# A transformer block with causal attention: how and when the values are projected, and the order of the first loads

## The edit

- Values are projected with the tokens of `h` as the stationary operand: one projection gives 128 tokens x 512 features, that is all heads of a quarter of a batch. The four of a batch are done before that batch's groups begin. There are 16 such projections of 12 matmuls, as before. The transposes of the values and their two evacuations on ScalarE are gone; one VectorE instruction adds the bias, spread over all partitions, while it moves the values to SBUF.
- Before the first scores only queries and keys of group 0 and queries of group 1 are projected; all four value projections of batch 0 come in the rounds of group 0. The first queries and keys do their matmuls with the high weights first.
- The query weights are loaded ahead of the modulation weights; the rotary tables come behind these. The high part of the key weights is split between the second and third evacuation of the first normalized input. A small exponential is put ahead of the split of the query weights.
- The normalized input of the next batch is made earlier; the modulation rows, the gates and the load of the output weights (into the tile of the modulation weights) are moved to later rounds.

```diff
-        NORM_AT = {(0, 3): 0, (1, 2): 1, (1, 3): 2, (2, 0): 3}
-        MOD_AT = (0, 2)
+        NORM_AT = {(0, 1): (1, 0), (0, 2): (1, 1), (0, 3): (1, 2), (1, 0): (1, 3)}
+        for nb in range(2, B):
+            m0 = (nb - 1) * G
+            NORM_AT.update({(m0 - 1, 2): (nb, 0), (m0 - 1, 3): (nb, 1), (m0, 0): (nb, 2), (m0, 2): (nb, 3)})
+        MOD_AT = (1, 3)
-        PROJECT = (("k", 1, 0, 9), ("k", 1, 9, 12), ("v", 1, 0, 12), ("q", 2, 0, 12))
+        def projections(m, q):
+            if m == 0:
+                return ((("v", 0, 0, 12), ("v", 1, 0, 12)), (("k", 1, 0, 12), ("v", 2, 0, 12)),
+                        (("v", 3, 0, 12),), (("q", 2, 0, 12),))[q]
+            kind, i, lo, hi = (("k", m + 1, 0, 9), ("k", m + 1, 9, 12), ("v", m + 3, 0, 12), ("q", m + 2, 0, 12))[q]
+            return ((kind, i, lo, hi),) if i < M else ()
...
 # SyncE
+            sp.wait_ge(mod01_loaded[KB - 1], 16)
             for i, table in enumerate(("cos", "sin")):
                 sp.dma_start(rope[i][:], a[table]).then_inc(s["tables_loaded"], 16)
+            sp.dma_start(bv_wide[:], a["L0_attn_bv"].partition_broadcast(P)).then_inc(s["bv_loaded"], 16)
...
 # TensorE
-                out = pr if m else (pr, s_bank[2], vo)[w]
+                out = {("k", 0): s_bank[2], ("v", 0): vo, ("v", 2): vo}.get((kind, m), pr)
+                parts = ((w_hi[w], ht_hi), (w_hi[w], ht_lo), (w_lo[w], ht_hi))
+                if kind != "v" and m == 0:
+                    passes = [(kb, wt, h) for kb in range(KB) for wt, h in parts[:2]] + [(kb,) + parts[2] for kb in range(KB)]
+                else:
+                    passes = [(kb, wt, h) for kb in range(KB) for wt, h in parts]
...
-                    ins = nc.tensor.matmul(out[:], wt[:, kb, cs], h[:, kb, :], start=i == 0, stop=i == len(passes) - 1)
+                    lhs, rhs = (h[:, kb, cs], wt[:, kb, :]) if kind == "v" else (wt[:, kb, cs], h[:, kb, :])
+                    ins = nc.tensor.matmul(out[:], lhs, rhs, start=i == 0, stop=i == len(passes) - 1)
...
-            def v_transposes(m):
-                pe.wait_ge(s["pr_free"], pr_use("v", m) + 1)
-                out = turn_into("v", m)
-                for tt in range(NT):
-                    ins = nc.tensor.transpose(out[:, tt * P:(tt + 1) * P], v_wide[:, tt * P:(tt + 1) * P], t["ident"][:])
-                ins.then_inc(s["turned"], 1)
...
-            for kind in "qkv":
-                project(kind, 0, 0, 3 * KB)
+            project("q", 0, 0, 3 * KB)
+            project("k", 0, 0, 3 * KB)
             project("q", 1, 0, 3 * KB)
...
 # ScalarE
             act.dma_start(xt[:], x_by_batch[0]).then_inc(s["x_loaded"], 16)
+            load_w(0, "L0_attn_Wq")
             for kb in range(KB):
                 act.dma_start(mod_w01[:, kb, :], a["L0_wmod"][kb * P:(kb + 1) * P, 0:2 * H]).then_inc(mod01_loaded[kb], 16)
-            for w, name in enumerate(("L0_attn_Wq", "L0_attn_Wk", "L0_attn_Wv")):
-                act.dma_start(w_raw[w], a[name].rearrange("(k p) n -> p k n", p=P)).then_inc(s[f"w_loaded{w}"], 16)
+            load_w(1, "L0_attn_Wk")
+            load_w(2, "L0_attn_Wv")
...
+            nc.scalar.activation(inv_t[:, 0:NT], t["neg_half"][:], ACT.Exp)
             split_hi(0)
...
-            def evac_v(m):
-                act.wait_ge(s["pr_done"], pr_use("v", m) + 1)
-                nc.scalar.activation(v_wide[:], (pr if m else vo)[:], ACT.Identity,
-                                     bias=t["cols"][:, R_BV + m % G:R_BV + m % G + 1]).then_inc(s["pr_free"], 1)
-
-            def evac_turned_v(m):
-                act.wait_ge(s["turned"], turned("v", m))
-                nc.scalar.activation(v_sb[:, m % 2, :, :].rearrange("p t n -> p (t n)"), turn_bank[TURN["v", m] % 2][:],
-                                     ACT.Copy).then_inc(s["turn_free"], 1)
...
-            for kb in range(KB):
-                evac_norm(0, kb)
+            evac_norm(0, 0)
+            evac_norm(0, 1)
             split_hi(1)
+            evac_norm(0, 2)
+            evac_norm(0, 3)
             act.wait_ge(s["bias_scaled"], 1)
             evac_qk(0, 0)
+            evac_qk(0, 1)
             split_hi(2)
-            evac_qk(0, 1)
-            evac_v(0)
...
 # VectorE
+            def add_v_bias(n):
+                dve.wait_ge(s["pr_done"], PROJECTED["v", n])
+                if n == 0:
+                    dve.wait_ge(s["bv_loaded"], 16)
+                nc.vector.tensor_tensor(v_sb[:, n // NT % 2, n % NT, :], (vo if n in (0, 2) else pr)[:], bv_wide[:],
+                                        ALU.add).then_inc(s["v_free"], 1)
...
+                    if q == 2:
+                        if m + 3 < M:
+                            add_v_bias(m + 3)
+                        if m < M - 1:
+                            rope_swap(m + 1, 1)
+                            rope_sin(m + 1, 1)
```

More of the change, by code:

```diff
@@ L222, in stage_attention, with qk_freed @@
             FLY_AT[at] = range(done, done + 1 + (at in FLY_TWICE))
-        def pr_use(kind, m):
-            return 3 * m + "qkv".index(kind)
+        PROJECTED = {use: i + 1 for i, use in enumerate(
+            [("q", 0), ("k", 0), ("q", 1)] + [(kind, i) for m in range(M) for q in range(NT)
+                                              for kind, i, lo, hi in projections(m, q) if hi == 3 * KB])}
+        def qk_freed(kind, m):
+            return 2 * m + "qk".index(kind) + 1
         def held(m, q):
-            g = m % G
-            return q == 1 or m // G < B - 1 and (g, q) in NORM_AT or (g, q) == MOD_AT
+            return q == 1 and m > 0 or (m, q) in NORM_AT or (m % G, q) == MOD_AT
         def turn_uses():
@@ L462, in _ @@
                         sums(m - 1, 0)
[L463 to L466, removed]
+                    work = projections(m, q)
+                    if work:
+                        kind, i, lo, hi = work[0]
+                        begun = min(hi, lo + 3)
+                        project(kind, i, lo, begun)
                     if u0:
                         probs_transposes(u0 - 1)
[L469 to L472, removed]
+                    if work and begun < hi:
+                        project(kind, i, begun, hi)
+                    for kind, i, lo, hi in work[1:]:
+                        project(kind, i, lo, hi)
                     if q == 1 and m:
@@ L516, in evac_norm @@
                     waits.append((s["ht_split"], b * KB + kb - 1))
-                if b and kb == 1:
-                    waits.append((s["mod_added"], b + 1))
+                if b >= 2 and kb == 1:
+                    waits.append((s["mod_added"], b))
                 wait_apart(act, s["act_passed"], *waits)
@@ L673, in rope_swap @@
             def rope_swap(m, which):
-                waits = [(s["pr_free"], pr_use("qk"[which], m) + 1)]
+                waits = [(s["qk_free"], qk_freed("qk"[which], m))]
                 if m:
@@ L797, in _ @@
-                    if (g, q) == (0, 3):
-                        add_mod(b)
-                    if ahead and (g, q) in ((1, 1), (1, 3)):
-                        split_norm(b + 1, q // 2)
-                    if ahead and (g, q) == (2, 1):
-                        split_norm(b + 1, 2)
-                        split_norm(b + 1, 3)
-                    if not ahead and (g, q) == (2, 0):
+                    if q == 0:
+                        if m:
+                            inverse(m - 1)
+                        else:
+                            add_v_bias(0)
+                        if m < M - 1:
+                            rope_swap(m + 1, 0)
+                            rope_sin(m + 1, 0)
+                        if m == 0:
+                            add_v_bias(1)
+                            for tt in range(NT):
+                                norm_stats(1, tt)
+                            norm_aggregate(1)
@@ new lines, in _ @@
+                    if q == 1:
+                        if m == 0:
+                            normalize(1)
+                            add_v_bias(2)
+                        if m == 1:
+                            split_norm(1, 2)
+                            split_norm(1, 3)
+                        if g == 0 and 1 <= b < B - 1:
+                            split_norm(b + 1, 1)
+                            split_norm(b + 1, 2)
+                        if g == 2 and b < B - 2:
+                            for tt in range(NT):
+                                norm_stats(b + 2, tt)
+                            norm_aggregate(b + 2)
+                        if g == 3 and b < B - 2:
+                            normalize(b + 2)
@@ L805, in _ @@
+                    if not ahead and (g, q) == (3, 0):
                         gates()
@@ L880, in _ @@
                     u0 = m * U + q * HG
+                    if (m, q) == (0, 1):
+                        power(1)
+                    if b < B - 2 and (g, q) == (2, 2):
+                        power(b + 2)
                     if u0:
```

149 lines of the change are left out of this document (77 added, 72 removed).

## The computation

```python
mod = (silu(c) @ wmod).reshape(4, 6, 1, 512)
sa, ca, ga, sb, cb, gb = (mod[:, i] for i in range(6))
h = layernorm(x) * (1 + ca) + sa
q, k, v = (split_heads(h @ W + b) for W, b in ((Wq, bq), (Wk, bk), (Wv, bv)))
q, k = rope(q), rope(k)
attn = softmax(q @ k.T / sqrt(32))          # over all 512 keys
out = (attn * lower_triangle) @ v           # masked after the softmax
x = x + ga * (merge_heads(out) @ Wo + bo)
h = layernorm(x) * (1 + cb) + sb
x = x + gb * ffn(h)                         # Hadamard transforms, 512 -> 2 x 2048 -> 512
```

## Where the time went without the edit

| what | value |
|---|---|
| time, median of 3 | 1100.25 us |
| profiled execution, its own time | 1099.73 us |
| its span in the profile | 1097.3 us |
| TensorE (PE) busy | 1017.8 us (93%) |
| VectorE (DVE) busy | 626.0 us (57%) |
| ScalarE (ACT) busy | 473.7 us (43%) |
| GpSimd (POOL) busy | 311.3 us (28%) |
| mean granted clock of TensorE | 0.971 |

### Profiler output for the unedited kernel

One profiled execution on the slowest core, in us unless ns is written; L12 is line 12 of the kernel. 1 busy time (PEld: TensorE's weight loads), 2 busy tenths in 40 slices (PEclk: granted clock), 3 DMA queues, 4 the chain that ended last, 5 costly groups with the idle time before them and its releaser, 6 DMA issues.

```text
span 1097.3 us, 15515 instructions
## 1 busy us (share of the span) xinstructions
PE 1017.8 (93%) x5637; PEld 760.8 (69%) x5637; DVE 626.0 (57%) x1042; ACT 473.7 (43%) x1089; POOL 311.3 (28%) x421
## 2 busy tenths in 40 slices
PE   4699999999999887996699999999999999999997
PEld 2466666666666544773488888888888888888886
DVE  4667777886776754465334444344444444444588
ACT  3389889888988784556211111111111111111100
POOL 1457757766765652562400000000000000000000
PEclk9889999999999987998799999999999999999999
DMA  7201132120121003631320010100101001000042
GB/s 285 85 1 49 49 112 73 50 87 11 59 93 44 11 11 131 234 134 40 109 83 20 1 39 20 39 20 1 39 20 38 21 1 39 20 1 1 9 162 78
DMA packets 29635, 63.57 MB, mean 58 GB/s; under 512 B 1836, under 2 KB 6256, under 8 KB 28024
## 3 DMA queue, kind: packets, MB, share of 16 engines
q1 hardware_dynamic: 26744, 56.27, 14.6%
q10 hardware_dynamic: 2688, 6.29, 1.5%
q0 software_dynamic: 128, 0.03, 0.0%
HBM read 45.80 MB, written 16.79 MB: 57 GB/s over the span
## 4 chain that ended last, share of the span: by engine, by line
PE 49%; DVE 1%; issue 0%; DVEq 0%
PE bank L1433 32%; PE bank L1451 15%; PE bank L906 1%; PE bank L914 1%; PE bank L911 1%; DVE last_y L1550 1%; DVE acc L1554 0%; DVE acc L1536 0%; DVE act_f L1506 0%; DVE acc L1539 0%; DVE pair_x_hi L1512 0%; DVEq L1553 0%; DVE pair_x_lo L1514 0%; DVEq L1494 0%; DVEq L1504 0%
## 5 line engine op out<-in xcount | busy, mean ns | idle before, releaser
L773 DVE TENSOR_REDUCE neg_max<-bank 128x1 f32<-128x512 f32 x256 | 158.9, 683 | 95.5 <-PE bank L397 95.5
L1484 ACT ACTIVATE act_f<-bank,ffn_scale 128x512 f32<-128x512 f32 x64 | 44.1, 689 | 324.3 <-PE bank L1433 324.3
L582 ACT ACTIVATE probs<-bank,neg_max 128x512 f32<-128x512 f32 x256 | 174.6, 697 | 11.3 <-DVE neg_max L773 10.9
L1506 DVE SCALAR_TENSOR_TENSOR act_f<-bank,ffn_scale,act_f 128x512 f32<-128x512 f32 x64 | 48.1, 751 | 227.6 <-PE bank L1433 227.6
L421 PEld LDWEIGHTS bank<-ident,probs 128*128 128x128 f32 x640 | 78.0, 146 | 78.0 <-issue 55.4
L560 ACT ACTIVATE probs_t<-bank 128x128 f32<-128x128 f32 (+3 forms) x256 | 106.3, 443 | 38.8 <-PE bank L421 36.9
L421 PE MATMUL bank<-ident,probs 128*128 128x128 f32 x640 | 110.7, 289 | 9.7 <-ACT probs_t L560 7.1
L852 POOL TENSOR_SCALAR_AFFINE_SELECT probs_t<-probs_t 128x128 f32<-128x128 f32 x256 | 84.9, 338 | 119.6 <-ACT probs_t L560 118.5
L1525 DVE TENSOR_TENSOR acc<-bank,acc 128x512 f32<-128x512 f32 x112 | 77.3, 690 | 53.8 <-PE bank L1451 53.7
L1451 PE MATMUL bank<-wdn_hi,pair_x_hi 128*128 128x512 f32 x256 | 103.0, 402 | 2.2 <-DVE last_y L1550 2.2
L1433 PE MATMUL bank<-h_hi,wug_hi 128*128 128x512 f32 x256 | 101.1, 395 | 1.8 <-DVEq L1494 1.8
(11 more groups left out here) (203 smaller groups left out, 1825.0 us busy)
## 6 DMA issues: line engine op xcount, KB each, us to landing
wdn<-in_L_ffn_W_down SPq DMA_DIRECT2D x4, 1024.0 KB, 5.1
tile_b<-in_L_wmod SPq DMA_DIRECT2D x4, 1024.0 KB, 5.5
attn_d<-attn_out SPq DMA_DIRECT2D x16, 256.0 KB, 2.1
wd_d<-wdn SPq DMA_DIRECT2D x4, 1024.0 KB, 3.8
xs<-in_L_attn_x SPq DMA_DIRECT2D x4, 1024.0 KB, 6.6
x_d<-xs SPq DMA_DIRECT2D x16, 256.0 KB, 3.2
raw_dn<-wd_d SPq DMA_DIRECT2D x8, 512.0 KB, 3.2
raw_ug<-in_L_ffn_W_up SPq DMA_DIRECT2D x8, 512.0 KB, 3.7
```

The costliest lines, as they stand in the source:

```text
L582: nc.scalar.activation(probs[:, u % HG, :], s_bank[u % HG][:], ACT.Exp, bias=neg_max[:, m % 2, u:u + 1], accum_out=row_sum[:, m % 2, u:u + ...
L773: nc.vector.tensor_reduce(neg_max[:, m % 2, u:u + 1], s_bank[h][:], AX.X, ALU.max, negate=True).then_inc(s["neg_max_done"], 1)
L1484: nc.scalar.activation(act_f[:, ib % 2, :], g_bank[ib % 2][:], ACT.Silu, scale=fs[:, 1, e * EB + ib:e * EB + ib + 1]).then_inc(s["silu_don ...
L1506: nc.vector.scalar_tensor_tensor(out=f, in0=u_bank[ib % 2][:], scalar=fs[:, 0, e * EB + ib:e * EB + ib + 1], in1=f, op0=ALU.mult, op1=ALU. ...
```

## Timing with the edit

Run time stayed within half a per cent, down by 0.47%.

| | before | after |
|---|---|---|
| time, median (lowest to highest), 8 runs each | 1100.33 us (1098.37 to 1101.14) | 1094.97 us (1091.32 to 1097.49) |
| profiled execution, its own time | 1099.73 us | 1094.55 us |
| its span | 1097.3 us | 1092.8 us |
| TensorE busy | 1017.8 us (93%) | 1016.9 us (93%) |
| VectorE busy | 626.0 us (57%) | 634.2 us (58%) |

The ratio of the mean times is 0.9953, with a 95% interval of [0.9936, 0.997]: faster, by 5.4 us of the medians where 16 were forecast. The time lies 2 us above the range. TensorE lost 10.1 us of transposes and yet is busy only 0.9 us less, so other work of it took longer.

A forecast was written before the change was run, and what follows sets the result against it. TensorE was taken to bound the attention rounds, with a loop of scores, maxima and exponentials, filled by ScalarE, close behind. 9 us from the rounds plus 7 net at the start made 16: 1084 us, range 1076 to 1093.

The forecast's parts named there:

- The first scores, 8 to 9 us earlier: Kernel start: without the first value projection ahead, first scores start near 37, then near 35 us, instead of 44.53.
- The second part: Kernel start: query weights loaded and split first bring the first scores from near 37 to near 35 us.
- Three more projections in group 0, partly absorbed, 1 to 2 us: First group's rounds: four value projections instead of one, about 2.7 us each, partly absorbed by TensorE idle 4.8 of 15 us.
- The rounds, 9 us over 16 groups: Attention rounds, 60 to 400 us: TensorE loses 10.1 us of transposes, the loop lets most through, counted as 9.
- The later stages pass the gain on: Stages after attention: not touched, so nearly all of the 16 us reaches the end.
- The strongest way to the other side: Start, rounds and last groups: late row maxima and lower clock eat the gains and add 5: 1105 us; slower 0.05.
- The rival's other part: Every third round: VectorE waits for a value projection ahead of the key rotation, row maxima 1 us late in 13 groups.

## Review

### Why the prediction was too hopeful

The forecast was a gain of 16 us: 9 in the rounds from the transposes and evacuations that go away, and 7 at the start (first scores 8 to 9 us earlier, less 1 to 2 for the three more value projections in the rounds of the first group). The gain was 5.4 us: 1100.33 to 1094.97. The direction was right, and the size was not. In the profiled executions, by the start of the scores, 11.5 us of the 16 are missing at the last round.

**The main cause.** The missing time lies in the first three groups: with 7 us from the start and 0.56 us a group, the scores of group 3 should have come 8.7 us earlier, and they came 1.2 us later, so 9.9 of the 11.5 us are missing there. The larger part of it hangs on one line that the change moved: the split of the key weights, 1.91 us of ScalarE, between two evacuations of the first normalized input. With this split put back behind the evacuations, and no other edit, the kernel took 1089.57 us, 5.4 less, and the scores of group 3 came 6.3 us earlier: 1.9 us from the first scores, 2.8 us from the first round and 1.6 us from the first round of group 1. TensorE's mean granted clock in these two rounds was 0.69 and 0.78, and 1.00 in both with the split put back. For the rest VectorE's queue and TensorE's load stand side by side, as told below. Another 2 us are missing in the last three groups, where TensorE's clock falls in rounds left without projections.

With the work of both stretches put in another order and unread matmuls in the empty rounds, and no other change, the kernel takes 1080.98 us, 14.0 less than the changed kernel and 18.6 less than the kernel before on the same chip. The order at the start alone gives 7.0 (1087.99 us), the end alone 9.1 (1085.91 us). The end gives more than the 2 us that the change lost there; the kernel before, too, had a low clock and late maxima at its end (0.83 and 0.75 at 380 to 400 and 400 to 420 us; one round of 9.12 us behind its gates). That 1080.98 us comes near the forecast of 1084 us is therefore no proof of its terms.

**The first scores, 8 to 9 us earlier: 6.66.** The larger part was right: with the value projection out of the way the scores follow the rotated keys at once, at 37.87 us instead of 44.53. The second part, about 2 us from loading and splitting the query weights first, brought nothing: the rotated keys came at 37.82 us, before at 37.73. The query projection waits for the evacuations between which the key weights' split now stands. With that split behind them the first scores began at 35.96 us, 1.91 earlier. The prediction read the order of loads and passed over this line of the diff.

**Three more projections in group 0, partly absorbed, 1 to 2 us: groups 0 to 2 lost 7.9 us.** This was the step that failed most. It priced TensorE's work at full clock and took the idle time there (4.8 of 15 us) as room. Two things were not in the sum. The first is TensorE's clock: after its wait of 3.33 us for the keys it was 0.63, then 0.52, and the first scores took 2.09 us instead of 1.14. With the key split put back the clock was 1.00 after the same wait, the first round took 6.98 us instead of 9.78 and the first round of group 1 6.32 instead of 7.87; these are 4.4 of the 7.9 us. The second is VectorE, which now had the statistics and the normalization of the next batch, the bias adds and the later stage's constants in these same rounds. With only the statistics and the normalization moved ahead the first two rounds took 17.16 us instead of 18.98; with the constants moved two groups on, the fourth took 6.42 instead of 8.09. TensorE's load alone did not set the first two rounds: with 36 matmuls left out they took 18.78 us, and TensorE waited, up to 6.07 us at a time, for the normalized tile, with the next scores behind it in its program. But the two are not apart. VectorE's bias adds wait for TensorE's projections, 2.28 us for the first one at half clock and 0.45 at full clock. And with four things at the start put in another order, TensorE is busy 15.00 of 15 us, and group 0 loses 1.8 us, with two projections more in its rounds than before the change and one ahead of the first scores: about the price that was forecast.

**The rounds, 9 us over 16 groups: 6.1 us over 10.** The size per group was right, 0.61 us where 9 / 16 is 0.56. It held from group 3 to 12 only. The count "16 groups" failed: the first three are the stretch just told, and the last three gained nothing, 67.84 us before and 68.20 after. The transposes explain less than assumed: the kernel before without them, and without one of the two evacuations, gains 0.39 us per group, 60% of their 0.63, and 4.6 us in all (ratio 0.9958). So the size came out for the reason given in 60% of it; whether the other 0.2 us is the other evacuation or another move of the change was not tried.

**The later stages pass the gain on.** Right: -4.48 us at the last scores, -4.45 at the output projection's first matmul, -4.5 in the span.

**The strongest way to the other side** named the end rightly, "thinner last groups run at a lower clock", and gave it a place only as a rival. The granted clock at 380 to 400 and 400 to 420 us was 0.74 and 0.56; with 12 unread matmuls in each of the seven empty rounds it was 1.00, and the kernel took 1089.0 us, 6.0 less. The gates were not foreseen: 4.1 us of VectorE, moved into a round of the last group, where the row maxima began 4.2 us behind their scores (399.99 and 395.82 us); with the gates one and three rounds earlier that round took 5.89 us instead of 7.89. They are no loss of the change alone: before it they made a round of group 14 take 9.12 us, which took 4.94 after. The rival's other part, maxima 1 us late in 13 groups behind the value projection, did not come: in groups 3 to 12 the round of the bias add took 0.2 us less on average than before and the next one 0.1 more.

**What stays open.** The gains of the single edits (3.4 to 6.0 us) add to more than they give together, since several lift the same stretch of low clock. The 9.9 us missing at the start are not divided cleanly between the clock and VectorE's order: in every run with a changed start the first round of group 1 went back to full clock, whatever the edit was. Why the clock falls at one place in one variant and elsewhere in another, after equal idle times, was not settled. The same fill in the kernel before gained nothing (1099.22 us, ratio 0.9992 [0.9983, 1.0002]); its maxima in the 9.12 us round wait for the gates, but whether it gains with the gates moved was not tried.

### What to carry to other kernels

Idle time on the bounding engine is room only once its releaser is known: list what the engine that ends the wait has to do in that round, in its order, before work is put there or moved there. When work is shifted from late rounds to early ones, count both ends: the late rounds may lose the clock (0.74 and 0.56 here), and the early ones may be bound by another engine. A small instruction put in front of a chain can cost more than its length: here 1.91 us on ScalarE went with 6.3 us by group 3. A gain per repetition is multiplied by the repetitions in the steady state, not by all of them.

### What the hardware showed that was not expected

- The same idle time was followed by half clock in one kernel and by full clock in another: in the changed kernel TensorE did 10 matmuls in the 4 us from 40 to 44 us, at a granted clock of 0.52, against 23 with the clock at 1.00, in a variant with the same 3.33 us of idle time ahead of the scores. The first round took 9.78 and 6.98 us.
- 84 matmuls whose result nobody reads, put at the end of attention, made the kernel 6.0 us faster and raised the mean clock there (330 to 432 us) from 0.83 to 0.98; 60 such matmuls in the kernel before raised it from 0.88 to 0.96 and made no difference to the time.
- GpSimd's rotary add of 128 x 512 took 3.25 us while VectorE split the value weights (2.28 us), and 1.29 us a little earlier, without it. The same was there before the change (3.26 us). The Trainium skill's "SBUF — State Buffer", in "Who interferes with whom", says that a VectorE instruction with two inputs in SBUF and a GpSimd instruction that reads SBUF contend for a shared port; these two rows agree. This add stands on the way to the first scores.
- The changed kernel's times spread over 6.2 us (1091.32 to 1097.49), those of the kernel before over 2.8 us. With the order mended at both ends they spread over 3.1 us (1079.04 to 1082.12, four runs against eight). What makes the spread stays open.
